# Layer 0 begun at the first landing, its modulation columns moved inside it, deviations by square root and reciprocal

### Which function is being tuned?

```python
# layer 0: D = 128, T = 256, NH = 8
qh = (xt @ Wq.T).reshape(B, T, NH, dk).transpose(0, 2, 1, 3)
scores = scale * einsum('bhqd,bhkd->bhqk', qh, qh)
logits = (scores * cmask + (1.0 - cmask) * NEG) * rmask
ctx = einsum('bhqk,bhkd->bhqd', softmax(logits), qh)
x = x + transpose(ctx @ Wo.T)
# layer 1: DIM = 256, H = 16, DH = 128, MLP = 1024
shift1, scale1, gate1, shift2, scale2, gate2 = split(timestep_embed @ ada_w + ada_b, 6)
x1 = _ln(x) * (1.0 + scale1) + shift1      # _ln: (x - mu) * rsqrt(var + 1e-6)
x = x + gate1 * (attention(x1 @ qkv_w + qkv_b) @ out_w + out_b)
x2 = _ln(x) * (1.0 + scale2) + shift2
x = x + gate2 * (gelu(x2 @ ffn_w1 + ffn_b1) @ ffn_w2 + ffn_b2)
```

### Which lines change?

- No mask row is written by a matmul. The query weights come from memory already spread to 32 columns a head, so that one matmul makes a tile; the mask row's one is added by VectorE as a third column of `role`. The first load grows by 128 + 1 columns.
- 6 products of constants ahead of the queries in place of 13, with no wait for GpSimd's constants before them.
- `ada` is loaded in three parts; the eight products of modulation columns 0 and 1 stand ahead of the second turn of row maxima and those of 2 and 3 behind it, in another bank, and the second scores wait until VectorE has read them. One product of constants fewer ahead of the normalisation. The order of the loads changes.
- The deviation is a `Sqrt` on ScalarE with a bias of 1e-6 and a reciprocal on VectorE. Three single-column activations change ScalarE's function tables.

```diff
-FIRST_BUSY, LN_BUSY = 13, (4, 3)
+FIRST_BUSY, LN_BUSY = 6, (4, 3)
...
-        def ln_rstd(pool, l):
...
+        def ln_deviation(act, l):
+            if l == 0:
+                act.wait_ge(s("epsilon"), 1)
+            act.wait_ge(s(f"ln_moments{l}"), 1)
+            act.activation(deviation[:, l:l + 1], moments[:, l, 1:2], ACT.Sqrt, bias=epsilon[:, :]).then_inc(s(f"ln_deviation{l}"), 1)
 
         def ln_normal(dve, l, src):
+            dve.wait_ge(s(f"ln_deviation{l}"), 1)
+            dve.reciprocal(rstd[:, l:l + 1], deviation[:, l:l + 1]).then_inc(s(f"ln_rstd{l}"), 1)
...
-            for k in range(KT):
-                sp.dma_start(ada[:, k, :], ada_w[k]).then_inc(s("ld_ada"), 16)
-            load_chunk("v", 0)
+            load_ada(0)
             sp.dma_start(w_o[:, :, :, :], wo_t).then_inc(s("ld_w_o"), 16)
             load_qk(0)
-            load_chunk("v", 1)
+            load_ada(1)
+            load_qk(1)
+            load_chunk("v", 0)
...
-                for j in range(TILE_HEADS):
-                    h, o = TILE_HEADS * g + j, HEAD_ROWS * j
-                    mm = pe.matmul(bank_z[g][o:o + DK, 0:T], w_q[:, h * DK:(h + 1) * DK], x_in[:, :], start=False, stop=True)
-                mm.then_inc(s("queries"), 1)
+                pe.matmul(bank_z[g][:, 0:T], w_rep[:, g, :], x_in[:, :], start=True, stop=True).then_inc(s("queries"), 1)
...
             def scores_kq(g):
 
                 pe.wait_ge(s("left_with_max"), g + 1)
+                if g == 1:
+                    pe.wait_ge(s("modulation"), 1)
...
-            for g in range(TILES):
-                mask_rows(g)
             keep_busy(FIRST_BUSY, bank_warm)
...
             scores_kq(0)
-            for h in range(TILE_HEADS + 1, NH0 - 1):
-                busy_after(h + 1, banks[h])
+            busy_after(TILE_HEADS + 2, banks[TILE_HEADS + 1])
+
+            pe.wait_ge(s("ld_ada0"), 16)
+            modulation(0, (0, 1))
             max_rows(1)
-            keep_busy(2, banks[5])
+            modulation(0, (2, 3))
             scores_kq(1)
...
-            pe.wait_ge(s("ld_ada"), 16 * KT)
-            modulation(0)
             for k in range(KT):
                 gates(k)
-            keep_busy(2, bank_warm)
+            keep_busy(1, bank_warm)
             ln_turn(pe, 0, bank_x1)
...
+            act.activation(warm[:, 2:3], ones[:, 0:1], ACT.Sqrt)
+            ln_deviation(act, 0)
+            ln_modulate_act(act, 0, bank_x1, x1)
+            act.activation(warm[:, 0:1], ones[:, 0:1], ACT.Exp)
             act.wait_ge(s("gate_products"), KT)
             act.activation(gate_bc[:, :, :].rearrange("p g n -> p (g n)"), bank_gates[:, :], ACT.Copy)\
                .then_inc(s("gates_read"), 1)
-            ln_modulate_act(act, 0, bank_x1, x1)
...
+            act.activation(warm[:, 3:4], ones[:, 0:1], ACT.Sqrt)
+            ln_deviation(act, 1)
             act.activation(warm[:, 1:2], nmax1[:, 0, 0:1], ACT.Gelu)
...
-                dve.tensor_tensor(left[:, g, :], bank_z[g][:, 0:T], mask_bc[:, :], ALU.mult).then_inc(s("left"), 1)
+                dve.scalar_tensor_tensor(left[:, g, :], bank_z[g][:, 0:T], role[:, 2:3], mask_bc[:, :], ALU.add, ALU.mult)\
+                   .then_inc(s("left"), 1)
```

More of the change, by code:

```diff
@@ L55 @@
 SPLIT_MB = MB - 2
-FIRST_BUSY, LN_BUSY = 13, (4, 3)
-X_IN, W_Q, ROLES = 0, T, T + P
-FRONT = ROLES + 2
+FIRST_BUSY, LN_BUSY = 6, (4, 3)
+X_IN, W_REP, ROLES = 0, T, T + TILES * P
+FRONT = ROLES + 3
 MASK, TEMB, ADA_B, QKV_B, B1 = 0, T, T + 2, T + 14, T + 62
@@ L70, in row_roles @@
     import numpy as np
-    t = np.zeros((P, 2), np.float32)
+    t = np.zeros((P, 3), np.float32)
     for j in range(TILE_HEADS):
@@ L74, in row_roles @@
         t[o:o + DK, 0] = DK ** -0.5
-        t[o + MASK_ROW] = NEG, -NEG
+        t[o + MASK_ROW] = NEG, -NEG, 1.0
         t[o + MAX_ROW, 1] = 1.0
@@ L95, in build_program @@
         x_in = head[:, X_IN:X_IN + T]
-        w_q = head[:, W_Q:W_Q + P]
-        role = head[:, ROLES:ROLES + 2]
+        w_rep = head[:, W_REP:ROLES].rearrange("p (g n) -> p g n", g=TILES)
+        w_q = head[:, W_REP:ROLES].rearrange("p (h r) -> p h r", r=HEAD_ROWS)[:, :, 0:DK]
+        role = head[:, ROLES:ROLES + 3]
         tab = sb("tab", [P, TABLE])
@@ L103, in build_program @@
         ident = sb("ident", [P, P])
-        ada = sb("ada", [P, KT, 6 * DIM])
+        ada = sb("ada", [P, 3, KT, 2 * DIM])
         temb_wide = sb("temb_wide", [P, KT, P])
@@ L109, in build_program @@
         gate_bias = sb("gate_bias", [P, 2, DIM])
-        minus_half = sb("minus_half", [P, 1])
+        epsilon = sb("epsilon", [P, 1])
         stats = sb("stats", [P, 2, 6])
         moments = sb("moments", [P, 2, 2])
-        var_eps = sb("var_eps", [P, 2])
+        deviation = sb("deviation", [P, 2])
         rstd = sb("rstd", [P, 2])
-        mask_row = sb("mask_row", [1, P])
         w_o = sb("w_o", [P, 2, 2, P])
@@ L120, in build_program @@
         ones = nc.const_aps.tensor(1.0, [P, P], F32)
-        ones_row = nc.const_aps.tensor(1.0, [1, T], F32)
         left = sb("left", [P, TILES, T])
@@ L146, in build_program @@
         x2 = sb("x2", [P, DIM])
-        warm = sb("warm", [P, 2])
+        warm = sb("warm", [P, 4])
         xn = sb("xn", [P, DIM])
@@ L167, in build_program @@
         bank_sums, bank_context, bank_out0 = (banks[0], banks[4]), (banks[1], banks[5]), banks[6]
-        bank_gates, bank_mod = banks[2], (banks[3], banks[0])
+        bank_gates, bank_mod = banks[2], (banks[5], banks[0])
         bank_x1 = banks[4:6]
@@ L226, in _, with load_ada @@
         def _(sp):
+            def load_ada(part):
+                sp.dma_start(ada[:, part, :, :].rearrange("p k n -> p (k n)"), ada_w[part]).then_inc(s(f"ld_ada{part}"), 16)
             def load_qk(p):
@@ L238, in _ @@
             sp.wait_ge(s("ld_front"), 16)
-            for k in range(KT):
-                sp.dma_start(ada[:, k, :], ada_w[k]).then_inc(s("ld_ada"), 16)
-            load_chunk("v", 0)
+            load_ada(0)
             sp.dma_start(w_o[:, :, :, :], wo_t).then_inc(s("ld_w_o"), 16)
             load_qk(0)
-            load_chunk("v", 1)
+            load_ada(1)
+            load_qk(1)
+            load_chunk("v", 0)
             sp.dma_start(rows_bc[:, :], rows.partition_broadcast(P)).then_inc(s("ld_rows"), 16)
-            load_qk(1)
             load_chunk("o", 0)
             load_qk(2)
+            load_chunk("v", 1)
+            load_qk(3)
+            load_chunk("o", 1)
+            load_qk(4)
             load_chunk("v", 2)
-            load_chunk("o", 1)
-            load_qk(3)
-            load_qk(4)
+            load_ada(2)
             sp.wait_ge(s("weighed"), 2)
@@ L274, in _ @@
         def _(pool):
-            pool.memset(mask_row[:, :], 0.0).then_inc(s("zeroed"), 1)
             pool.memset(ident[:, :], 0.0).then_inc(s("zeroed"), 1)
             pool.memset(ones_c[:, :, :], 0.0).then_inc(s("zeroed"), 1)
-            pool.wait_ge(s("zeroed"), 3)
-            pool.memset(mask_row[:, :].rearrange("p (j r) -> p j r", j=TILE_HEADS)[:, :, MASK_ROW:MASK_ROW + 1], 1.0)\
-                .then_inc(s("constants"), 1)
+            pool.wait_ge(s("zeroed"), 2)
             pool.affine_select(out=ident[:, :], in_=ident[:, :], compare_op=ALU.not_equal, fill=1.0, base=0,
@@ L286, in _ @@
             pool.memset(v_cols[:, :, :, :, :], 0.0).then_inc(s("value_columns_zeroed"), 1)
-            pool.memset(minus_half[:, :], -0.5).then_inc(s("exponent"), 1)
+            pool.memset(epsilon[:, :], LN_EPS).then_inc(s("epsilon"), 1)
             pool.wait_ge(s("ld_table"), 16)
@@ L298, in _ @@
                                qkv_b[:, 0:2 * NH1].rearrange("p (w h) -> p w h", w=2), HALF_SCALE1, None, ALU.mult)                .then_inc(s("qk_bias"), 1)
-            ln_rstd(pool, 0)
             pool.wait_ge(s("ln_modulated0"), KT)
@@ L322, in _ @@
                     .then_inc(s("w2_split"), 1)
-            ln_rstd(pool, 1)
             pool.wait_ge(s("ln_modulated1"), KT)
@@ L334, in keep_busy @@
                     pe.matmul(bank[:, 0:P], ones, ones, start=True, stop=True)
[L336 to L340, removed]
             def queries(g):
@@ L345, in queries @@
                     pe.wait_ge(s("ld_front"), 16)
-                for j in range(TILE_HEADS):
-                    h, o = TILE_HEADS * g + j, HEAD_ROWS * j
-                    mm = pe.matmul(bank_z[g][o:o + DK, 0:T], w_q[:, h * DK:(h + 1) * DK], x_in[:, :], start=False, stop=True)
-                mm.then_inc(s("queries"), 1)
+                pe.matmul(bank_z[g][:, 0:T], w_rep[:, g, :], x_in[:, :], start=True, stop=True).then_inc(s("queries"), 1)
             def values():
                 for k in range(2):
-                    mm = pe.matmul(bank_values[:, k * P:(k + 1) * P], x_in[:, k * P:(k + 1) * P], w_q[:, :],
+                    mm = pe.matmul(bank_values[:, k * P:(k + 1) * P], x_in[:, k * P:(k + 1) * P], w_q,
                                    start=True, stop=True)
@@ L373, in max_rows @@
```

(27 more changed lines are left out.)

### What does the profiler show before the change?

How to read it: one execution, slowest core, us unless ns; L and a number is a source line. 1 busy time by engine, 2 the same in 40 slices (tenths; PEclk the granted TensorE clock), 3 DMA queues, 4 the chain that set the end, 5 groups by cost and what they waited for, 6 DMA issues and landing times.

```text
span 82.4 us, 1657 instructions; the slowest of 8 cores (80.1 to 82.4 us)
## 1 busy us (share of the span) xinstructions
PE 76.8 (93%) x658; PEld 65.8 (80%) x658; DVE 38.5 (47%) x88; ACT 25.3 (31%) x74; POOL 23.0 (28%) x34
## 2 busy tenths in 40 slices
PE   1999999999999999999999989999699999999970
PEld 1599778887789679869599979598677899999950
DVE  0000038963644210425847695639877723428520
ACT  6000070055800060024651313261042581046310
POOL 6720000000000309980000820039999200330000
PEclk9999999999999999999999999999999999999999
DMA  1689999999999300007787685988000000000001
GB/s 31 163 236 367 235 306 344 320 342 338 334 360 354 143 10 0 8 0 227 284 227 280 139 266 163 400 209 338 28 0 0 0 0 8 0 0 0 0 0 64
DMA packets 3607, 13.44 MB, mean 163 GB/s; under 512 B 400, under 2 KB 784, under 8 KB 3344
## 3 DMA queue, kind: packets, MB, share of 16 engines
q1 hardware_dynamic: 3600, 13.34, 49.9%
HBM read 13.21 MB, written 0.13 MB: 162 GB/s over the span
## 4 chain that ended last, share of the span: by engine, by line
PE 80%; DVE 9%; issue 5%; ACT 1%; POOL 1%; POOLq 0%; DVEq 0%
PE bank L489 13%; PE bank L334 11%; PE bank L501 8%; PE bank L540 6%; PE bank L509 5%; PE bank L412 5%; PE bank L583 5%; PE bank L395 4%; DVE max_cols L699 4%; PE bank L530 3%; PE bank L384 3%; PE bank L340 3%; PE bank L403 2%; DVE qk L748 2%; PE bank L518 2%
## 5 line engine op out<-in xcount | busy, mean ns | idle before, releaser
L489 PE MATMUL bank<-x,wqk 128*128 128x128 f32 x128 | 15.5, 276 | 0.1
L489 PEld LDWEIGHTS bank<-x,wqk 128*128 128x128 f32 x128 | 14.8, 192 | 0.3 <-DVE x L219 0.3
L312 POOL TENSOR_TENSOR wo<-wo,gate_bc 128x1024 f32<-128x1024 f32 x4 | 9.4, 2356 | 16.0 <-DMA wo<-w_out_dram 15.9
L334 PEld LDWEIGHTS bank<-const-float32-1.0 128*128 128x128 f32 x78 | 12.3, 237 | 1.8 <-issue 1.5
L334 PE MATMUL bank<-const-float32-1.0 128*128 128x128 f32 x78 | 13.4, 328 | 0.0
L650 ACT ACTIVATE prob<-bank,nmax 128x128 f32<-128x128 f32 x16 | 5.7, 363 | 9.8 <-DVE nmax L755 9.8
L195 POOL TENSOR_SCALAR var_eps<-moments 128x1 f32<-128x1 f32 x2 | 0.5, 228 | 28.2 <-DVE moments L191 28.2
L540 PE MATMUL bank<-wo,at 128*128 128x256 f32 x32 | 8.1, 380 | 0.0
L501 PE MATMUL bank<-wv,x 128*128 128x512 f32 x16 | 7.5, 593 | 0.0
L748 DVE SCALAR_TENSOR_TENSOR qk<-bank,qk_b 128x512 f32<-128x512 f32 x8 | 5.5, 684 | 3.2 <-PE bank L489 3.2
L530 PEld LDWEIGHTS bank<-prob_t,v_sb 128*128 128x128 f32 x32 | 4.8, 191 | 1.7 <-issue 1.2
(11 more groups left out here) (94 smaller groups left out, 111.5 us busy)
## 6 DMA issues: line engine op xcount, KB each, us to landing
wqk<-w_qk_dram SPq DMA_DIRECT2D x8, 512.0 KB, 12.8
wv<-w_v_dram SPq DMA_DIRECT2D x4, 512.0 KB, 10.2
wo<-w_out_dram SPq DMA_DIRECT2D x4, 512.0 KB, 10.1
exp<-w_dram SPq DMA_DIRECT2D x2, 1024.0 KB, 6.4
ada<-ada_w_dram SPq DMA_DIRECT2D x2, 768.0 KB, 5.8
rows_bc<-rows_dram SPq DMA_DIRECT2D x1, 512.0 KB, 12.9
w_o<-wo_t_dram SPq DMA_DIRECT2D x1, 256.0 KB, 9.0
head<-front_dram SPq DMA_DIRECT2D x1, 193.0 KB, 2.4
```

The lines of the kernel that those rows point to most:

```text
L312: pool.tensor_tensor(wo[:, g, :, :], wo[:, g, :, :], gate_bc[:, 0, :].unsqueeze(1).to_broadcast([P, HPG, DIM]), ALU.mult)\
L334: pe.matmul(bank[:, 0:P], ones, ones, start=True, stop=True)
L489: mm = pe.matmul(bank_qk[p % 2][:, w * D:(w + 1) * D], wqk[:, p, k, w, :], x1[:, k, :], start=(k == 0), stop=(k == KT - 1))
```

### What were the times without the change?

| what | value |
|---|---|
| time, median of 2 runs | 84.33 us (84.28 to 84.38) |
| time of the profiled execution | 84.25 us |
| its span on the slowest core | 82.4 us |
| spans of the 8 cores | 80.1 to 82.4 us |
| TensorE busy | 76.8 us, 93% of the span |
| VectorE busy | 38.5 us, 47% |
| ScalarE busy | 25.3 us, 31% |
| GpSimd busy | 23.0 us, 28% |
| TensorE's share of the chain that ended last | 80% |
| loads | 13.44 MB moved, mean 163 GB/s |

### What was expected?

TensorE was taken to bound layer 0 and its seam to layer 1, except where VectorE's row maxima hold it. The sum 84.33 - 4 - 1.1 gave 79.2 us; the prediction was 79.3 us, range 78.0 to 81.4 us.

### Faster or slower?

Run time went down by 3.5%.

The changed kernel took 81.79 us (median of 12 runs, the fastest 80.88 us) against 84.37 us of the kernel before (10 runs). The ratio is 0.965, 95% interval 0.961 to 0.969. The median includes four runs that the ratio leaves out: one of 92.0 us, in which one die ran at a lower clock, and three of 82.2 to 82.8 us, more than 1.5% above the fastest. The profiled execution took 81.31 us, its slowest core 79.5 us from first to last instruction, the eight cores 77.7 to 79.5 us.

A forecast was written before the change was run, and what follows sets the result against it.

The forecast's parts named there:

- Queries at the first landing: Start of layer 0: queries start when their data lands, about 6 us earlier, about 2 us given back; gain about 4 us.
- the two or three microseconds: Start of layer 0: TensorE's clock rises that much later, called likelier than staying slow; time 80 to 81 us.
- the strongest way to slower: Layer 0: sparser start keeps TensorE at the slow rate, doubling 14 us; about 93 us; slower by over 2%: chance 0.03.
- The columns inside layer 0: Layer 0: modulation replaces filler only partly and the second scores wait for its read; estimated 0.8 us back.
- The place behind the projection freed: After the projection: 16 modulation records (1.68 us) and one filling product (0.22 us) leave.
- Net 1.1 us: Layer 0 to the seam: gain from records leaving after the projection, less 0.8 us given back within layer 0.
- Layer 1 unchanged: Second normalisation gains nothing, as TensorE's own products reach as far as before; table loads lie behind other engines' work.

### Why the forecast of 79.3 us missed

The main cause of the measured outcome (84.37 us before, 81.79 us after) is the early start of layer 0, less a fall of TensorE's clock that the moved modulation columns bring with them. The start alone: with the columns at their old place, the queries begun late and all the rest of the change in place, the kernel took 84.86 us, 1.002 times the kernel before; with the early start put in it took 80.5 and 80.6 us in two runs, and 83.2 and 86.0 us in two in which the clock of the slowest core had fallen (mean 0.979 and 0.939). The fall: with 4 products of 128 columns and 0.22 us each set ahead of the pairs of narrow ones, the ratio went from 0.965 to 0.953 (two runs), although work was added, and the profile had one core of 8 that fell in place of 8.

Point by point, in the mean of the 8 cores' profiles:

- **Queries at the first landing, forecast 4 us gained: 4.7.** The place was right, the size low. The queries started 5.5 us earlier, of which 0.8 us was given back; I had said 6 us and 2 us, with queries, values and first scores at half rate. The first scores took 1.2 us as before. TensorE reached the full rate during or right behind the queries and values, on all cores before 6.9 us of the span; in the kernel before its warm-up products took 0.22 us a record up to 9.6 us on the slowest core. So the rate did not rise late either, by the two or three microseconds that I had called likelier than the strongest way to slower. The Trainium skill, page "TensorE: Matmul & The Clock Gate", Part 1, says that the array starts at half rate and that activity releases it; the traces agree, 0.22 us a record at first and 0.11 us later.
- **The columns inside layer 0, forecast 0.8 us back: 1.0** (7.48 us from the first row maximum to the second scores for 6.47).
- **The place behind the projection freed, forecast 1.9 us: 1.8.** 0.38 us of it needs the new deviation; with the power on GpSimd put back, the turn waits 0.35 us for it.
- **"Net 1.1 us" from the move of the columns: this is the step that failed.** It took TensorE's rate as settled once it was up. Inside layer 0, 16 records of products with one moving column each, in two stretches of 0.8 us, were followed on all 8 cores by a granted clock of 0.50, for 3.4 us on six and 6.8 us on two. From the second scores to the end of the projection it took 8.8 us for 6.8: 2.0 us lost, so the move of the columns cost 1.2 us net instead of bringing 1.1. With products of 128 columns and about the same duration in their place no core of the profile fell, and 0, 1 and 2 cores in the three other runs; with layer 0 started late again and the columns inside it, 6 of 8 cores fell in the profile.
- **The strongest way to slower, a start so sparse that TensorE stays at the slow rate through layer 0,** had the right engine and the wrong moment and cause. The rate came up early. It fell afterwards, behind the narrow products.
- **Layer 1 unchanged, forecast 0: 0.95 us longer in this profile** (51.92 for 50.97). VectorE's division of the probabilities, 0.42 us when alone, took 1.83 us where it met GpSimd's gating of the output weights. The timeline of core 6 after:

```profile
42.53 2.36 POOL L313 TENSOR_TENSOR wo<-wo,gate_bc 128x1024 f32<-128x1024 f32 x1 [7.88 <-DMA wo<-w_out_dram]
...
43.33 1.83 DVE L761 TENSOR_TENSOR prob<-prob,inv 128x256 f32<-128x256 f32 x1
...
45.09 0.68 DVE L748 SCALAR_TENSOR_TENSOR qk<-bank,qk_b 128x512 f32<-128x512 f32 x1
```

  The 8 divisions took 4.65 us a core before and 5.55 us after, 0.90 us more, which is the size of the growth. Over the 56 cores of the seven kernels' profiles (before, changed, and five with the columns, the fill or the start varied) layer 1 is 0.8 us longer for each microsecond more of divisions, with a correlation of 0.93. GpSimd's instruction starts when its weights have landed, so an earlier layer 1 meets it at other moments. The Trainium skill, page "Trainium Architecture — The Big Picture", section "What this means for kernel authors", calls the port that VectorE and GpSimd share an exclusive lock; the trace agrees, as the division ends 0.27 us after GpSimd's instruction. That this is the cause of the 0.95 us was read from the traces and not tried by moving GpSimd's work.

The sum: 4.72 - 1.01 - 2.01 + 1.83 - 0.95 = 2.58 us of span, against 5.1 forecast. Without the 2.01 us alone it would have been 4.6.

What stays open: why the clock never fell behind the columns' old place in the kernel before (21 runs, every core at a mean of 0.996 or more), nor in 10 runs with the late start and the rest of the change, yet did on 2 of 8 cores once layer 0 started early. Each time 16 narrow records stand between the projection and the gates. The same 16 ahead of the second normalisation (66.4 us on core 7 of the changed kernel) were followed by no fall in any profile. In every profile a fall came only behind narrow products, but they do not bring it everywhere, and what else must come together is not shown.

### What carries over to other kernels?

Work moved into a hole that products of constants kept dense is not free even if it fits: look at the width of what replaces them, and try some dense products between narrow ones; here four of them, 0.9 us that computes nothing, bought 1.2% (two runs). Read the granted clock on every core, by stretches, since the moment of a fall differs and the slowest core is not a fair sample; and read it in every run, since one profile can miss falls that others have. Warm-up products that run past the landing of the first data delay the kernel: with the columns at their old place, row maxima that started 4.8 us earlier made the mean span 3.8 us shorter.

### What did the runs show that was not expected?

**A wait of TensorE for nothing the profile shows.** In the kernels that ran layer 0 early and at the full rate, some cores stopped in the middle of the context products. With the columns put back behind the projection, core 3, and with 128-column products in their place in layer 0, core 6 (chain of waits):

```profile
17.96 1.22 PE bank L404 x36
19.17 1.43 issue
20.61 1.07 PE bank L404 x28
```

```profile
18.83 1.00 PE bank L404 x28
19.82 0.79 issue
20.61 1.28 PE bank L404 x36
```

The second kernel has 8 more records ahead of this point, and the stop comes 8 records earlier in the group: it sits at the same count of TensorE's instructions. The Trainium skill, page "Runtime: NRT & Kernel Launch", section "Instruction fetch mechanics", says that each engine's instructions arrive in blocks by a DMA queue of their own, and that crossing a block is mostly hidden. The traces agree on the blocks: they record five transfers of 16 KB on the queue that the profile names "instruction". If such a block is the cause, up to 1.4 us of it was not hidden here. In these two kernels the first one lands at 16.0 to 19.3 us of the span, by core. The cores that stopped for about 0.8 us or more are the three on which it landed last (19.04, 19.08 and 19.29 us), and each went on 1.3 to 1.6 us behind that landing. In the changed kernel it landed at 18.7 us on core 5, with TensorE at the lower clock, and nothing stopped. That a late block is what they waited for was read from the traces; no run moved that transfer.

**The fall came at other moments on other cores.** In the changed kernel the cores that reached the full rate first (0, 3, 7: scores begun at 5.8 to 5.9 us) fell first, at 14.5 to 14.9 us, two of them for 6.8 us and one for 3.4; the others (scores begun at 6.6 to 6.9 us) fell at 16.1 to 17.1 us, for 3.4 us.
